# The sums of the query softmax: from ScalarE's accumulator to one VectorE reduction per tile

## The diff under test

The eight exponentials of a tile no longer accumulate. Behind the wait for them, VectorE sums all heads of the tile in one reduction, waits for it through a new semaphore `q_sum`, and then takes the reciprocals as before. The calls in VectorE's loop pass the tile's buffer number instead of its parity.

```diff
-        q_max, q_exp, q_rec, q_norm = sems("q_max q_exp q_rec q_norm")
+        q_max, q_exp, q_sum, q_rec, q_norm = sems("q_max q_exp q_sum q_rec q_norm")
...
             def q_exps(t, s):
                 act.wait_ge(q_max, t + 1)
                 for h in range(HEADS):
-                    act.activation(qs[s][:, h * DH:(h + 1) * DH], qs[s][:, h * DH:(h + 1) * DH], ACT.Exp, bias=qmax[:, s % 2, h:h + 1],
-                                   accum_out=qsum[:, s % 2, h:h + 1]).then_inc(q_exp, 1)
+                    act.activation(qs[s][:, h * DH:(h + 1) * DH], qs[s][:, h * DH:(h + 1) * DH], ACT.Exp,
+                                   bias=qmax[:, s % 2, h:h + 1]).then_inc(q_exp, 1)
...
-            def q_second(t, s):
+            def q_second(t, r):
+                s = r % 2
                 dve.wait_ge(q_exp, HEADS * t + HEADS)
+                dve.tensor_reduce(qsum[:, s, :], qs[r].rearrange("p (h n) -> p h n", h=HEADS), AX.X, ALU.add).then_inc(q_sum, 1)
+                dve.wait_ge(q_sum, t + 1)
                 dve.reciprocal(qrec[:, s, :], qsum[:, s, :]).then_inc(q_rec, 1)
...
-                    q_second(QR * i + s + 1, (s + 1) % 2)
+                    q_second(QR * i + s + 1, (s + 1) % QR)
```

## The program it belongs to

```python
q = (x @ Wq.T + bq).reshape(R, C, H, D).transpose(0, 2, 1, 3)   # R = 1, C = 1250, H = 8, D = 64
k = (x @ Wk.T + bk).reshape(R, C, H, D).transpose(0, 2, 1, 3)
q = q.mean(axis=0)
k = k.mean(axis=0)
q = jax.nn.softmax(q, axis=-1) * D ** (-0.5)
k = jax.nn.softmax(k, axis=-2)
...
context = jnp.einsum('hnd,bhne->bhde', k, v)
out = jnp.einsum('hnd,bhde->bhne', q, context)
```

## Baseline

| | us |
|---|---|
| median of 3 runs | 373.09 (372.35 to 374.38) |
| the profiled execution's own time | 374.53 |
| its span in the profile | 372.6 |
| TensorE busy | 296.5 (80%) |
| VectorE busy | 244.9 (66%) |
| ScalarE busy | 173.1 (46%) |
| GpSimd busy | 74.5 (20%) |

### Its profile

The page is one execution under the profiler, slowest core; times in us unless marked ns, Lnnn a source line. Parts: engine busy times, 40 slices in busy tenths (PEclk is TensorE's granted clock), DMA queues, the critical chain, the costliest instruction groups (busy, mean ns, idle before and its releaser), DMA issues.

```text
span 372.6 us, 6790 instructions
## 1 busy us (share of the span) xinstructions
PE 296.5 (80%) x2159; PEld 183.7 (49%) x2160; DVE 244.9 (66%) x488; ACT 173.1 (46%) x419; POOL 74.5 (20%) x72
## 2 busy tenths in 40 slices
PE   0415779998888979989999998689973169999991
PEld 0404346664544435555555554355642157777760
DVE  2999966778777556445451456567767517888882
ACT  1434744779888642224431677521113046555520
POOL 0075980001222110000000000000000243656432
PEclk9999998999999989999999999899995559999998
DMA  7430302000000012003351054492120142443310
GB/s 277 153 117 0 114 0 81 35 0 2 0 4 0 0 43 71 0 2 113 114 167 56 7 178 155 150 334 81 66 105 2 14 129 84 118 124 120 120 55 0
DMA packets 17301, 29.72 MB, mean 80 GB/s; under 512 B 3627, under 2 KB 8107, under 8 KB 17152
## 3 DMA queue, kind: packets, MB, share of 16 engines
q1 hardware_dynamic: 13232, 20.93, 17.2%
q0 software_dynamic: 2800, 7.31, 6.5%
q10 hardware_dynamic: 1248, 1.21, 1.2%
HBM read 24.24 MB, written 7.09 MB: 84 GB/s over the span
## 4 chain that ended last, share of the span: by engine, by line
PE 51%; DVE 24%; ACT 10%; DMA 6%; issue 5%; POOL 1%; DVEq 1%; ACTq 0%; SPq 0%; POOLq 0%
PE ps L348 12%; PE ps L508 11%; PE ps L350 10%; PE ps L349 10%; DMA stage<-w 3%; ACT qf L732 3%; ACT one L732 3%; DVE small L896 2%; PE ps L386 2%; DVE small L880 2%; PE ps L598 2%; DMA X<-x 2%; DVE one L1112 2%; DVE small L998 2%; DVE one L1160 2%
## 5 line engine op out<-in xcount | busy, mean ns | idle before, releaser
L325 POOL DMA_INDIRECT two<-token_rows,small x17 | 17.3, 1019 | 172.3 <-DVE small L1255 162.3
L508 PE MATMUL ps<-one,two 128*128 128x420 f16 (+1 forms) x240 | 42.4, 340 | 0.8 <-DVE one L1095 0.8
L348 PE MATMUL ps<-one 128*128 128x128 f16 (+1 forms) x170 | 41.1, 261 | 1.1 <-DVE one L1284 0.7
L350 PE MATMUL ps<-one 128*128 128x128 f16 (+1 forms) x170 | 41.1, 260 | 0.0
L349 PE MATMUL ps<-one 128*128 128x128 f16 (+1 forms) x170 | 40.7, 258 | 0.0
L348 PE MATMUL ps<-one,wt 128*128 128x420 f16 (+1 forms) x96 | 34.3, 357 | 2.9 <-DVE one L911 2.6
L349 PE MATMUL ps<-one,wt 128*128 128x420 f16 (+1 forms) x96 | 34.4, 358 | 0.0
L350 PE MATMUL ps<-one,wt 128*128 128x420 f16 (+1 forms) x96 | 34.3, 357 | 0.0
L508 PEld LDWEIGHTS ps<-one,two 128*128 x240 | 23.5, 98 | 19.6 <-issue 1.0
L358 PE MATMUL ps<-cst,two 128*128 128x128 f32 x40 | 9.7, 424 | 25.2 <-DVE two L905 19.5
L1112 DVE SCALAR_TENSOR_TENSOR one<-stage,one 128x1024 f16<-128x1024 f32 (+1 forms) x16 | 19.5, 1224 | 12.6 <-ACT one L784 12.6
(11 more groups left out here) (193 smaller groups left out, 734.6 us busy)
## 6 DMA issues: line engine op xcount, KB each, us to landing
stage<-w SPq DMA_DIRECT2D x16, 512.0 KB, 4.0
token_rows<-X SPq DMA_DIRECT2D x5, 512.0 KB, 3.3
stage<-g SPq DMA_DIRECT2D x4, 512.0 KB, 3.6
wt<-b2f SPq DMA_DIRECT2D x1, 2048.0 KB, 10.5
X<-x SPq DMA_DIRECT2D x1, 1024.0 KB
stage<-wk SPq DMA_DIRECT2D x2, 512.0 KB, 10.0
stage<-wq SPq DMA_DIRECT2D x2, 512.0 KB, 4.0
stage<-wv SPq DMA_DIRECT2D x2, 512.0 KB, 3.7
```

Source lines behind the costliest of these rows:

```text
L325: pool.indirect_dma_start(out=rb[:, j, :], out_offset=None, in_=token_rows, in_offset=bass.IndirectOffsetOnAxis(ap=token_i[:, j:j + 1], ax ...
L348: pe.matmul(o, lhs[0], rhs[0], start=start, stop=False)
L350: return pe.matmul(o, lhs[1], rhs[0], start=False, stop=stop)
L508: mm = pe.matmul(o, xn[s][:, a, bass.ds(m * P, P)], at[:, a, n0:n0 + n], start=(a == 0 and s == 0), stop=(a == T - 1 and s == 1))
```

## Expected

The prediction took a ring of waits between VectorE and ScalarE in the query stage as the bound, with no engine full. Its terms, -1.3 - 0.4 + 0.7, about -1 us, gave 372.1 us, range 369.8 to 374.4.

## On the chip

Slower: a run takes 0.58% more time than it did.

The changed kernel takes 374.68 us (median of 8 runs, 373.85 to 377.21) where the kernel before takes 372.73 us beside it: a ratio of 1.0058, 95% interval 1.0032 to 1.0085, so about 2 us slower. The two profiles alone would not show that.

What follows compares the result with a forecast made beforehand.

Steps and rivals of the forecast that it cites:

- The ring as the limit of the loop: Query-stage loop: maxima, exponentials, accumulator reads, reciprocal and VectorE's preparation of the next tile set the pace, 4.31 us; no engine is full.
- The ring shortens by 0.15 to 0.2 us per tile, 1.3 us in the sum: Query-stage loop: ScalarE's part falls 0.9 us, a VectorE reduction adds about 0.72; 1 to 1.5 us less over eight tiles.
- the estimated 0.22: ScalarE's exponentials without reads: 0.22 us between starts, 1.9 us for eight, estimated from the reads' share and two wider activations.
- The first two tiles, where ScalarE's queue leads, save 0.4 us: Query stage, first two tiles: ScalarE's queue sets the pace there, so taking out its reads may save another 0.4 us.
- VectorE's nearly 4 us of work per tile: Query-stage loop: VectorE's work per tile after the change allows a gain of no more than about 0.3 us per tile.
- The last tile's sum costs 0.7 us: End of the query stage: the last sum stands between the turned tile and the reciprocal while TensorE waits, costing 0.7 us.
- The sum: Whole kernel: -1.3 us in the loop, -0.4 in the first two tiles, +0.7 at the stage's end, about -1 us.
- The way to slower that the prediction named: Query stage: exponentials stay near 0.33 us, TensorE's longer pause prolongs 0.43 us matmuls; near 376 us; over 0.5% slower: 0.13.

## Looking back

### Why the prediction was wrong

The forecast was 372.1 us, about 1 us less; measured were 374.7, about 2 us more (2.5 on a second timing). The main cause is that each new VectorE reduction stands behind the exponentials on the same chain that ScalarE's reads have left: in the loop it takes back what the reads gave, ahead of the loop it meets a VectorE that has no time left, and behind the loop a waiting TensorE. The runs account for about 1.5 of the 2 us; the rest stays open. Of the ten tiles (0 to 9), 0 and 1 are summed ahead of VectorE's loop and 9 behind it: with tiles 0 and 1 summed by ScalarE again, and the sum of tile 9 taken ahead of the step of tile 8 that had delayed it, the kernel took 372.93 us beside 373.12 for the kernel before; so the two ends hold the loss.

*The ring as the limit of the loop: right.* The prediction said that maxima, exponentials and reciprocal form a ring and no engine is full. With reads and sums both left out, a tile takes 3.57 us instead of 4.31, and the kernel 368.59 instead of 373.18 us. So the reads were on the ring: the 0.74 us that ScalarE's part lost all come off it.

*The ring shortens by 0.15 to 0.2 us per tile, 1.3 us in the sum: mis-sized.* ScalarE's part fell by 0.74 us (2.76 to 2.02), not 0.9: its exponentials start 0.24 us apart without reads, not the estimated 0.22. Against that stand 0.72 us of reduction and wait, as forecast. What is left is 0.02 per tile, and 0.10 over the loop (30.24 to 30.14 us between its first and its last tile). The 0.22 was estimated from two activations of another shape, from PSUM, which were a poor gauge; the 0.24 stood in the trace as the distance from an exponential to its read, and the estimate went below it. The Trainium skill, in "VectorE: DVE Perf Modes", section "The TRN2 errata — SBUF-src ops pay a fixed extra latency per instruction", gives ScalarE 224 cycles and one per element from SBUF to SBUF at 1.2 GHz, which for 64 elements makes an estimate of (224 + 64) / 1.2 = 240 ns. The trace agrees for the distance from start to start: eight in 2.02 us, the last of them 0.33 long, are (2.02 - 0.33) / 7 = 0.24 apart.

*The first two tiles, where ScalarE's queue leads, save 0.4 us: the step that failed.* It took ScalarE's queue for the only one that counts there and left VectorE's out of the sum. From the first use of tile 1's projection to that of tile 2's, VectorE had 0.46 us of idle time in 4.96. Two reductions of 0.70 each cost 1.4 less 0.46, about 0.9; measured are 0.89 more (5.85), and 0.88 from tile 0 on (8.89 to 9.77), the same in both profiles of the changed kernel. With these two tiles put back the way took 4.96 again. The forecast named VectorE's nearly 4 us of work per tile as a bound in the loop but did not ask where it was full already.

*The last tile's sum costs 0.7 us: right.* The prediction put it on the chain to the reciprocal, with TensorE waiting. From the loop's last tile to the turn (transposition) of tile 9 on TensorE it is 0.75 us more (9.03 to 9.78). Added by itself to the kernel before, that one reduction made the same 0.73 (9.76) and cost 0.6 us of time (373.69 beside 373.12); taken early in the changed kernel, the extra was gone (9.05).

*The sum.* Ahead of the loop, in it and behind it the runs give 0.88 - 0.10 + 0.75 = 1.53 us, against a forecast of -0.4 - 1.3 + 0.7. That is within the measured interval of the first timing (1.2 to 3.2 us) and just under that of the second (1.6 to 3.2); of the two medians, 2.0 and 2.5, it leaves 0.4 to 1.0 us that these stretches don't account for. In the four kernels with a part of the change the same sum of stretches comes within 0.15 us of the measured difference (0.80 and 0.67 us with the last sum early, 0.50 and 0.49 with tiles 0 and 1 put back, -0.22 and -0.19 with both, 0.71 and 0.57 with the last sum added to the kernel before), so the rest shows in the whole change alone.

*The way to slower that the prediction named* was another: exponentials that keep their pace of 0.33, and a longer stretch of slow matmuls. The pace went to 0.24. In the changed kernel's first profile TensorE stayed at its lower clock for 6.8 us instead of 3.4, and the stretch from the turn of tile 9 to the first matmul of the aggregation was 1.1 us longer; but with the same pause of 3.36 us that stretch was 30.2 to 30.4 us in three other profiles, against 30.15 before. That the unexplained rest is such stretches in some executions is possible and was not shown.

### What to carry to other kernels

Work moved from one engine to another gains only as much as the chain gets shorter by it; here it stayed between the same two waits, and 0.74 us on one engine became 0.72 on the other. Price the first and the last pass of a loop apart from the steady one: there the receiving engine may have too little idle time (0.46 us here for 1.4 us of work), or another engine may stand waiting for exactly this result. Where a term of the sum is 0.9 against 0.72, a gap of 0.02 us in an estimated pace, over eight instructions, decides.

### What the runs showed of the hardware

- An accumulator read shows as 0.185 us in its row, but costs 0.09: with it, exponentials start 0.33 us apart, without it 0.24. The exponential's own row is 0.332 in both, so rows alone don't tell what can be saved.
- The mean granted clock of an execution, 0.91 or 0.945, says nothing of its typical time here: of 44 timings of the kernel before, the 26 at about 0.91 have a median of 373.13 us and the 18 at about 0.945 one of 373.18. In the changed kernel's first profile TensorE is at its lower level (1.2 GHz) from about 20 to 44 us, in its second only from about 41 to 45; both come to `q_first` of tile 0 at 84 us. From 20 to 44 us VectorE is busy for 23.6 us in either, TensorE for 10.0 and 10.3.
- Behind TensorE's pause ahead of the turn of tile 9 the granted clock went to the lower level (0.50; the lengths are worked out from the mean clock of each us) for about 3.4 us in five profiles, after pauses of 2.64 or 3.36 us; for 6.8 us in the changed kernel's first profile, after 3.36; and not at all in two, after 2.64 (both edits at once) and 2.65 (no sums). The stretch to the aggregation was 30.15 to 30.38 us in the five, 31.23 in the one, and 29.92 and 29.82 in the two.
- The start of the kernel differs between executions by more than the effect: `q_first` of tile 0 began between 81.90 and 85.38 us in the eight profiles, while the stretches from there to the turn of tile 9 repeat within 0.02 us where the code is the same.
